# Six products a tile copied out by ScalarE and multiplied by GpSimd, with new loads, a new ScalarE order and a new end of the last tile

### What does this kernel compute?

```python
# feat_emb (2048, 32, 64), kernel (64, 496, 64), W (256, 496), b (256,), all float32
rows, cols = np.triu_indices(32, k=1)
p = feat_emb[:, rows, :]
q = feat_emb[:, cols, :]
pij = jnp.einsum('bpe,dpe,bpd->bp', p, kernel, q)
return pij @ W.T + b
```

### What does the change do?

Of each of the three "in" groups, units 1 and 3 no longer go to VectorE: ScalarE copies the terms from PSUM to SBUF (`take_out`), which frees the PSUM buffer, and GpSimd multiplies them in place (24 units in all). ScalarE sums a batch unit in four parts of four activations, one, two, two and three units behind it, instead of two parts of eight. The sums of "in" groups, and the bank behind a save, are placed six units later instead of four. The kernel's loads are cut anew, and three of them go ahead of the constants, which have semaphores of their own. In the last tile four parts of the output instead of two are made beside units; the last group but one is folded; sums are made ahead of the turned copy's wait, and the second and the first half of the output end on ScalarE and VectorE.

```diff
-POOL_UNITS = ()
+POOL_UNITS = ((6, 1), (6, 3), (11, 1), (11, 3), (19, 1), (19, 3))
...
-KERNEL_LOADS = [1, 2, 3, 2, 3, 4, 4, 6, 6]
+KERNEL_LOADS = [1, 1, 2, 2, 3, 4, 4, 6, 8]
...
-LAG = {"quad": 8, "in": 4, "bank": 4}
+LAG = {"quad": 8, "in": 6, "bank": 6}
...
-LAST_UNFOLDED = (P - 2, P - 1)
+LAST_UNFOLDED = P - 1
...
-LAST_Y = {107: 0, 113: 1}
+LAST_Y = {74: (0, 0), 102: (0, 1), 108: (1, 0), 119: (1, 1)}
+LAST_Y_SAVED = max(at for at, (o, _) in LAST_Y.items() if o == 0) + 2
...
-            def sum_group(t, g):
+            def sum_round(t, g, c):
                 nonlocal rounds
                 if folded(t, g):
                     wait_fold(pe, t, g)
+                elif c == 0:
+                    pe.wait_ge(products_ready, products_by(False, t, POS[g, GROUP - 2]))
                 else:
                     wait_products(pe, t, g)
                 pe.wait_ge(rounds_summed, rounds)
                 wait_bank(t, g)
-                for c in range(1 if folded(t, g) else 2):
-                    sum_rows(t, g, c, slice(0, 128), 0, True).then_inc(rounds_summed, 1)
-                    rounds += 1
+                sum_rows(t, g, c, slice(0, 128), 0, True).then_inc(rounds_summed, 1)
+                rounds += 1
...
             remaining = [g for g in SUM_ORDER if tail(last, g)]
-            known = [k for k in Y_PARTS[1] if k != SUM_BANKS - 1]
             for g in remaining[:-2]:
-                sum_group(last, g)
-            pe.wait_ge(products_ready, products_by(False, last, N - 3))
+                sum_round(last, g, 0)
+            sum_round(last, P - 1, 0)
+            sum_round(last, remaining[-2], 0)
+            sum_round(last, P - 1, 1)
             pe.wait_ge(turned_saved, TILES)
-            for k in known:
-                y_part(1, k, k == known[0])
             pe.wait_ge(y_parts_done, parts)
-            for k in known:
-                if k not in LAST_Y.values():
-                    y_part(0, k, False)
-            for g in remaining[-2:]:
-                sum_group(last, g)
+            y_part(1, BANKS - 1, False)
+            y_part(0, BANKS - 1, True)
             pe.wait_ge(sums_saved, SUM_BANKS * TILES)
-            for o in range(2):
+            for o in (1, 0):
                 y_part(o, SUM_BANKS - 1, False).then_inc(last_y_ready, 1)
...
+            dve.wait_ge(y_saved, 2 * TILES - 1)
+            dve.wait_ge(last_y_ready, 2)
+            nc.vector.tensor_tensor(last_y_sb[0], last_y[0], last_y_sb[0], ALU.add).then_inc(last_y_added, 1)
...
-                for e in range(8):
-                    pair = home(t, g, i)[:, part, EMB * e:EMB * e + EMB]
-                    at = 16 * (g - P) + 8 * part + e
+                for e in range(4 * part, 4 * part + 4):
+                    pair = home(t, g, i)[:, e // 8, EMB * (e % 8):EMB * (e % 8) + EMB]
+                    at = 16 * (g - P) + e
                     done = nc.scalar.activation(pair, pair, ACT.Copy, accum_out=batch_sums[:, i, at:at + 1])
-                if part == 1:
+                if part == 3:
                     done.then_inc(batch_units_summed, 1)
...
-            load_k(0)
-            act.dma_start(sel_sb[:], sel).then_inc(consts_landed, 16)
-            act.dma_start(bias_sb[:], bias).then_inc(consts_landed, 16)
-            act.dma_start(ident_sb[:], ident).then_inc(consts_landed, 16)
-            for a in range(1, len(KERNEL_LOADS)):
+            for a in range(3):
+                load_k(a)
+            act.dma_start(sel_sb[:], sel).then_inc(sel_landed, 16)
+            for a in range(3, len(KERNEL_LOADS)):
                 load_k(a)
             act.dma_start(wt_sb[:], wt).then_inc(w_landed, 16)
-            act.wait_ge(consts_landed, 48)
+            act.dma_start(ident_sb[:], ident).then_inc(ident_landed, 16)
+            act.dma_start(bias_sb[:], bias).then_inc(bias_landed, 16)
...
-                    for part in range(2):
-                        if at - 1 - 2 * part >= 0 and ORDER[at - 1 - 2 * part] in BATCH_UNITS:
-                            m = BATCH_UNITS.index(ORDER[at - 1 - 2 * part])
+                    if t == TILES - 1 and at == LAST_Y_SAVED:
+                        save_y(t, 0)
+                    for part, behind in enumerate((1, 2, 2, 3)):
+                        if at >= behind and ORDER[at - behind] in BATCH_UNITS:
+                            m = BATCH_UNITS.index(ORDER[at - behind])
                             if m not in SUMMED_BY_POOL:
                                 sum_batch_unit(t, m, part)
             save_sums(TILES - 1, SUM_BANKS - 1)
-            act.wait_ge(y_stored, 32 * (TILES - 1))
             wait_fold(act, TILES - 1, P - 3)
-            for o in range(2):
-                act.wait_ge(last_y_ready, o + 1)
-                nc.scalar.activation(last_y_sb[o], last_y[o], ACT.Identity, bias=bias_sb[:, o:o + 1]).then_inc(y_saved, 1)
+            act.wait_ge(last_y_ready, 1)
+            nc.scalar.activation(last_y_sb[1], last_y[1], ACT.Identity, bias=bias_sb[:, 1:]).then_inc(y_saved, 1)
```

More of the change, by code:

```diff
@@ L160, in folded @@
 def folded(t, g):
-    return GROUPS[g][0] == "quad" and not (t == TILES - 1 and g in LAST_UNFOLDED)
+    return GROUPS[g][0] == "quad" and not (t == TILES - 1 and g == LAST_UNFOLDED)
 def by_pool(g, i):
@@ L321, in bass_pair_interactions @@
         y_ps = ctx.enter_context(nc.psum_tensor("y_ps", [128, COLS], F32))
-        last_y = (y_ps[:, :], terms[(N * TILES - 3) % TERM_RING][:, 0, :])
+        last_y = (terms[(N * TILES - 3) % TERM_RING][:, 0, :], y_ps[:, :])
         last_y_sb = (y_sb[:, :], seconds[:, (P * TILES - 3) % SECOND_RING, 0, :COLS])
-        consts_landed = sem("consts_landed")
+        sel_landed = sem("sel_landed")
+        ident_landed = sem("ident_landed")
+        bias_landed = sem("bias_landed")
         w_landed = sem("w_landed")
@@ L348, in bass_pair_interactions @@
         last_y_ready = sem("last_y_ready")
+        last_y_added = sem("last_y_added")
         y_stored = sem("y_stored")
@@ L471, in _ @@
                 load_quad(t + 1, 6, True)
-            sp.wait_ge(y_saved, 2 * TILES - 1)
+            sp.wait_ge(last_y_added, 1)
             sp.dma_start(out[0, TILES - 1], last_y_sb[0]).then_inc(y_stored, 16)
@@ L523, in half_turn @@
                     wait_slot(n)
+                    if t == 0:
+                        pe.wait_ge(ident_landed, 16)
                     pe.wait_ge(batch_units_summed, units_summed(False, len(BATCH_UNITS) * (t + 1) - 1))
@@ L624, in beside @@
                 if t == TILES - 1 and at in LAST_Y:
-                    of, item = t, ("y", 0, LAST_Y[at])
+                    of, item = t, ("y", *LAST_Y[at])
                 elif of == TILES - 1 and item[0] == "y":
@@ L641, in _ @@
                     if (t, at) == (0, min(SLOTS)):
-                        pe.wait_ge(consts_landed, 48)
+                        pe.wait_ge(sel_landed, 16)
                     begun = beside(t, at)
@@ L762, in save_y @@
                     act.wait_ge(y_stored, 16 * (2 * t + o))
-                act.wait_ge(y_parts_done, BANKS * (2 * t + o + 1))
+                act.wait_ge(y_parts_done, BANKS * 2 * t + (BANKS * (o + 1) if t < TILES - 1 else BANKS - 2))
+                if 2 * t + o == 0:
+                    act.wait_ge(bias_landed, 16)
                 nc.scalar.activation(y_sb[:, :], y_ps[:, :], ACT.Identity, bias=bias_sb[:, o:o + 1]).then_inc(y_saved, 1)
-                act.wait_ge(y_saved, 2 * t + o + 1)
-                act.dma_start(out[o, t], y_sb[:, :]).then_inc(y_stored, 16)
-            load_k(0)
-            act.dma_start(sel_sb[:], sel).then_inc(consts_landed, 16)
-            act.dma_start(bias_sb[:], bias).then_inc(consts_landed, 16)
-            act.dma_start(ident_sb[:], ident).then_inc(consts_landed, 16)
-            for a in range(1, len(KERNEL_LOADS)):
+                if t < TILES - 1:
+                    act.wait_ge(y_saved, 2 * t + o + 1)
+                    act.dma_start(out[o, t], y_sb[:, :]).then_inc(y_stored, 16)
+            for a in range(3):
+                load_k(a)
+            act.dma_start(sel_sb[:], sel).then_inc(sel_landed, 16)
+            for a in range(3, len(KERNEL_LOADS)):
                 load_k(a)
             act.dma_start(wt_sb[:], wt).then_inc(w_landed, 16)
-            act.wait_ge(consts_landed, 48)
+            act.dma_start(ident_sb[:], ident).then_inc(ident_landed, 16)
+            act.dma_start(bias_sb[:], bias).then_inc(bias_landed, 16)
             for t in range(TILES):
```

### What does the profiler show before the change?

How to read it: one execution, slowest core, us unless ns; L and a number is a source line. 1 busy time by engine, 2 the same in 40 slices (tenths; PEclk the granted TensorE clock), 3 DMA queues, 4 the chain that set the end, 5 groups by cost and what they waited for, 6 DMA issues and landing times.

```text
span 598.8 us, 26146 instructions
## 1 busy us (share of the span) xinstructions
PE 579.0 (97%) x10320; PEld 269.5 (45%) x10320; DVE 566.3 (95%) x496; ACT 505.9 (84%) x4121; POOL 358.8 (60%) x82
## 2 busy tenths in 40 slices
PE   4999999999999999989999999998999999999996
PEld 1334345345544546434454554533555454533452
DVE  3999999999999999999999999999999999999991
ACT  0399999999089999999639999999926999999981
POOL 1664737764976473673787365666487746376630
PEclk9899999999999999999999999999999999999999
DMA  8995051407301325033800403321650050600000
GB/s 341 420 412 190 3 190 62 138 24 284 126 20 38 143 74 195 3 143 124 281 23 20 153 29 118 149 92 54 217 208 3 21 178 3 230 3 3 3 3 36
DMA packets 13515, 71.24 MB, mean 119 GB/s; under 512 B 1872, under 2 KB 1872, under 8 KB 10832
## 3 DMA queue, kind: packets, MB, share of 16 engines
q1 hardware_dynamic: 10512, 58.99, 27.2%
q10 hardware_dynamic: 2880, 10.58, 4.4%
HBM read 67.47 MB, written 2.10 MB: 116 GB/s over the span
## 4 chain that ended last, share of the span: by engine, by line
PE 96%; DMA 2%; issue 1%; ACTq 0%; ACT 0%
PE terms L514 72%; PE sums L550 18%; PE y_ps L606 4%; DMA k_sb<-in_k 2%; PE terms L616 1%; PE terms L529 1%; PE y_ps L616 0%; ACT seconds L799 0%; ACTq L771 0%; ACT pair_sums L745 0%; ACT pair_sums L751 0%; ACTq L770 0%; ACTq L769 0%; ACTq L719 0%
## 5 line engine op out<-in xcount | busy, mean ns | idle before, releaser
L738 ACT ACTIVATE batch_products<-batch_products 128x64 f32<-128x64 f32 x2048 | 489.5, 241 | 16.7 <-DVE batch_products L679 14.1
L712 POOL TENSOR_TENSOR firsts<-firsts,seconds 128x2048 f32<-128x2048 f32 x78 | 358.6, 4599 | 220.9 <-DVE seconds L679 220.9
L514 PE MATMUL terms<-x_sb,k_sb 64*32 64x512 f32 x5888 | 448.8, 597 | 10.1 <-DMA k_sb<-in_k 8.7
L738 ACT ACTIVATION_READ_ACCUMULATOR batch_products<-batch_products 128x1 f32 x2048 | 384.5, 188 | 0.0
L514 PEld LDWEIGHTS terms<-x_sb,k_sb 64*32 64x32 f32 x5888 | 153.8, 106 | 191.7 <-issue 87.6
L550 PE MATMUL sums<-firsts,sel_sb 64*32 64x512 f32 (+1 forms) x1456 | 215.1, 593 | 5.0 <-issue 4.8
L679 DVE TENSOR_TENSOR firsts<-terms,quad_x 128x1024 f32<-128x1024 f32 x160 | 194.7, 1217 | 13.0 <-PE terms L514 12.6
L679 DVE TENSOR_TENSOR seconds<-terms,quad_x 128x1024 f32<-128x1024 f32 x160 | 194.6, 1216 | 1.4 <-PE terms L514 0.7
L514 PE MATMUL terms<-k_sb,x_sb 64*32 64x512 f32 x2048 | 176.6, 591 | 0.0
L679 DVE TENSOR_TENSOR batch_products<-terms,batch_x 128x1024 f32<-128x1024 f32 x128 | 155.7, 1217 | 4.8 <-PE terms L514 4.2
L514 PEld LDWEIGHTS terms<-k_sb,x_sb 64*32 64x32 f32 x2048 | 56.4, 106 | 59.2 <-issue 28.7
(11 more groups left out here) (12 smaller groups left out, 17.3 us busy)
## 6 DMA issues: line engine op xcount, KB each, us to landing
inner_x<-in_x_in SPq DMA_DIRECT2D x12, 2048.0 KB, 8.6
x_sb<-in_x SPq DMA_DIRECT2D x32, 512.0 KB, 4.5
quad_x<-in_x_quads SPq DMA_DIRECT2D x24, 512.0 KB, 5.3
batch_x<-in_x_batch SPq DMA_DIRECT2D x4, 1024.0 KB, 7.2
k_sb<-in_k ACTq DMA_DIRECT2D x2, 1536.0 KB, 35.9
k_sb<-in_k ACTq DMA_DIRECT2D x2, 1024.0 KB, 27.6
k_sb<-in_k ACTq DMA_DIRECT2D x2, 768.0 KB, 16.7
out_y<-y_sb ACTq DMA_DIRECT2D x6, 256.0 KB, 4.4
```

The source lines that it names most:

```text
L514: mm = pe.matmul(terms[n % TERM_RING][32 * q:32 * q + 32, h, :], fixed, moving, start=True, stop=True, tile_position=(64 * h, 32 * q), ski ...
L712: nc.gpsimd.tensor_tensor(first, first, second, ALU.add).then_inc(folds_ready, 1)
L738: done = nc.scalar.activation(pair, pair, ACT.Copy, accum_out=batch_sums[:, i, at:at + 1])
```

### How long did it take before?

| | |
|---|---|
| time, median of 3 | 600.66 us (599.82 to 601.2) |
| the profiled execution's own time, and its span | 600.78 us, 598.8 us |
| TensorE matmul (PE) busy | 579.0 us, 97% |
| VectorE (DVE) busy, instructions | 566.3 us, 95%, 496 |
| ScalarE (ACT) busy | 505.9 us, 84% |
| GpSimd (POOL) busy | 358.8 us, 60% |
| ScalarE's 2048 accumulating activations | 489.5 us, 241 ns each |
| ScalarE's copies of 128x512 from PSUM | 570 ns each |
| GpSimd's 78 folds of 128x2048 | 4599 ns each |
| granted clock of TensorE, mean | 0.997 |

### What happened to the run time?

New time over old: 1.0223, so slower.

The changed kernel took 614.06 us (median, 613.29 to 614.87) against 600.79 for the kernel before; the ratio is 1.0223 with a 95% interval of 1.0202 to 1.0245. That is 13.3 us slower, where 1.2 us faster was forecast, and outside the range.

The account below looks back on a forecast made before the run. It took VectorE to set the pace through a tile, ScalarE just behind. Net copy cost 8.3 us, minus 4.5 at the start and 5 at the end, gave -1.2 us: 599.4 us, range 592 to 606.

Parts of the forecast that it names:

- copies of 0.95 us, 22.8 in all: In the batch phase: ScalarE gains six 128x1024 PSUM copies a tile, 0.95 us each, 5.7 a tile, 22.8 in all.
- 14.5 us of this would be taken from ScalarE's waits at the tile's border: At the tile borders: the turned-copy wait shrinks about 9 us, other waits 5.5, leaving a net cost of 8.3 us.
- the strongest way to the other side: TensorE's three buffers make it stop at late ScalarE copies, border waits stay, time 606 us; no own chance, slower overall 0.32.
- VectorE sets the pace: Through a tile: VectorE sets the pace, ScalarE just behind; VectorE loses six products a tile, 6.8 us.
- the start would give 4.5 us: At the start: the second wait for the kernel, 3.5 us, vanishes, with about 1 us of slow clock after it.
- the end would give 5 us: Last tile: two of four output passes move into the tile, one sums pass goes, two saves hide; minus 5 us.
- GpSimd could take the multiplies: In the tiles: GpSimd, busy 60%, can take 24 half-size multiplies.

### Why was the prediction wrong?

The main cause: from a tile's first batch unit to the last of its "in" groups ScalarE had no room, and the time of the copies it was given there went into the path that sets the end. With the six units alone taken back the kernel took 590.5 us, against 614.1 with them. Between ScalarE's first activation and the last turned copy 23.8 us more passed with them, and the 24 copies have 23.8 us in the records (0.99 each), 21.4 if each is counted to the start of ScalarE's next instruction. With copies cut to 0.20 us, their order and the freeing of buffers kept, the kernel took 597.0: 6.0 us of ScalarE's time, counted in the same way, cost 6.4, as 21.4 us cost 23.5.

The parts of the prediction:

- That ScalarE would get copies of 0.95 us, 22.8 in all, in a stretch without room: right, 0.99 and 23.8.
- That 14.5 us of this would be taken from ScalarE's waits at the tile's border (9 ahead of the turned copies, 5.5 elsewhere): wrong, and this is the step that failed. Without the run's first and last wait, ScalarE's idle time at the borders was 54.7 us before, 54.8 after, and 52.3 with the six units taken back. Ahead of the turned copies it was 12.4 us before and 11.1 after; ahead of the first batch sums of the second to fourth tile it was 3.96 and 0.59 us in each tile of both kernels.
- Why the border gave nothing is in part argued. Idle time there is of use only if ScalarE may fall behind among the batch units and catch up there. At 16 places TensorE's matmuls stood until ScalarE's copy was done (11.8 us), so ScalarE, being late, made TensorE late too; behind the last copy of a tile another 16 to 17 us pass before the turn, and ScalarE, done earlier, idles as before. When ScalarE was given extra copies that free no buffer, with every product on VectorE, the kernel took 607.1 us. There ScalarE's wait ahead of the first turned copy did shrink, from 2.87 to 1.17 us; in the later tiles TensorE stood up to 3.26 us until ScalarE had saved the one bank of sums, and its granted clock then fell to 0.50. At a clock of 1.00 that kernel would take about 603 us, an estimate from its four executions: 15.3 us of ScalarE's time for some 12 us. So most of ScalarE's time costs even where ScalarE frees no buffer of TensorE, and how much the freeing adds is not settled.
- The prediction named TensorE's stop at a late copy as the strongest way to the other side, with the waits at the border "as long as they are", and gave it 606 us. By its own terms that way sums to 600.7 + 22.8 - 4.5 - 5 = 614.0: the range was cut off below the sum of its own rival. That this is the measured time to a tenth is luck, because the terms were a little off both ways: 23.8 us of copies instead of 22.8, 8.0 us gained at the start and the end instead of 9.5, and 1.7 us gained in the tiles by the rest of the change, which the sum lacks.
- That VectorE sets the pace: half right, and it hid a second error. VectorE was busy for 147.0 of 150 us, but the chain of the kernel before was TensorE's by 96%. With ScalarE's copies short and its batch units spread over the tile, TensorE was busy for 149.5 of 150 us while VectorE had 9 us to spare; the tile still took 143.5 us, 0.8 more than with its batch units spread and every product on VectorE. So the 27 us taken off VectorE (24 x 1.13) bought nothing there: two engines were nearly full, and one was relieved. How much of TensorE's 149.5 us could be had by another order was not tried.
- That the start would give 4.5 us: right, 4.2. TensorE's second wait for the kernel is gone, and the granted clock of the first 16 us went from 0.97 to 1.00.
- That the end would give 5 us: near, 3.8.
- That GpSimd could take the multiplies: right. They took 2.39 us each, and VectorE's products kept their length beside them (1215 to 1219 ns in both kernels). The Trainium skill, "Perfetto Trace Analysis", section "Optimizing Scalar/DVE Operations", warns that the two share an SBUF read port and that work moved between them might not help; nothing of the sort shows in these rows.

The same section of the Trainium skill says that with VectorE saturated, offloading some work to ScalarE "may make sense". The trace of the kernel before already spoke against it here: 118.84 of 120 us from 30 to 150 us were busy on ScalarE, though its share of the whole run was 84%.

Giving ScalarE room by spreading the batch units over the tile cut the cost of the six units from 23.5 to 11.2 us (604.3 against 593.1). Of these 11.2, 8.3 went when the copies were cut short, and TensorE's waits for the copies went with them. That points to the time for which a copy, behind sums in ScalarE's order, holds one of TensorE's three buffers; the same edit also shortened ScalarE's own time, and the two were not told apart. The last 2.9 us stay unexplained.

### What carries over to other kernels?

Before moving work to an engine, read its busy share in the very stretch where the work will land, and not over the run: an engine at 84% overall can be at 99% there. The prediction had read that; what it missed comes next. Idle time elsewhere helps only if the engine may lag that far, and each buffer that another engine waits to get back from it can limit how far that is. Where two engines are both nearly full, as here, do not count on a gain from relieving one of them. And work out the strongest rival from the same terms as the forecast, and let the range reach it.

### What was not expected of the hardware?

Records of ScalarE's copies overlap what comes next. Three independent copies of 128x168 to 128x176 from SBUF, 331 to 336 ns each in the records, took 0.79 us together. A copy of 128x1024 from PSUM has a record of 0.99 us, and the sum behind it starts after 0.89. So adding up records counts about 0.1 us too much for each copy.
